# One set of row transposes in another bank, and pieces of the TensorE order moved

**Trace summary.** One profiled execution on the slowest core, in us unless ns is written; L12 is line 12 of the kernel. 1 busy time (PEld: TensorE's weight loads), 2 busy tenths in 40 slices (PEclk: granted clock), 3 DMA queues, 4 the chain that ended last, 5 costly groups with the idle time before them and its releaser, 6 DMA issues.

```text
span 2412.3 us, 55277 instructions
## 1 busy us (share of the span) xinstructions
PE 2348.3 (97%) x21224; PEld 1325.7 (55%) x21224; DVE 1978.4 (82%) x4007; ACT 1267.8 (53%) x2281; POOL 281.7 (12%) x390
## 2 busy tenths in 40 slices
PE   8989999999999999999999999999999999998998
PEld 4545555555555555555555555555555555555554
DVE  6778887888888888888888888888878888778776
ACT  4545555555555555555555555555555555555443
POOL 0001111011111011111011110111110111101221
PEclk9999999999999999999999999999999999999999
DMA  6322323323323323323323233233233232332231
GB/s 207 89 70 74 107 71 90 94 76 98 98 66 98 96 72 107 83 79 94 89 86 103 70 95 94 74 100 94 67 101 91 76 107 71 90 76 58 72 102 49
DMA packets 160277, 213.11 MB, mean 88 GB/s; under 512 B 19376, under 2 KB 119824, under 8 KB 156048
## 3 DMA queue, kind: packets, MB, share of 16 engines
q1 hardware_dynamic: 159440, 208.53, 31.1%
q10 hardware_dynamic: 576, 1.05, 0.1%
HBM read 73.19 MB, written 33.55 MB: 44 GB/s over the span
## 4 chain that ended last, share of the span: by engine, by line
PE 76%; DVE 15%; issue 5%; ACT 2%; SPq 0%; DMA 0%; DVEq 0%; POOL 0%; POOLq 0%; ACTq 0%
PE bank_a L459 21%; PE bank_y L459 20%; PE bank_x L459 14%; PE bank_kf L524 4%; DVE q_feat_lo L841 3%; PE bank_qf L578 3%; DVE k_feat_lo L834 3%; PE kv_ps L550 2%; PE bank_nm L607 2%; PE bank_x L624 2%; PE bank_x L486 1%; PE kv_ps L556 1%; PE bank_a L486 1%; DVE stats L786 1%; PE bank_nm L612 1%
## 5 line engine op out<-in xcount | busy, mean ns | idle before, releaser
L694 ACT ACTIVATE k_feat<-bank_kf 128x512 f32<-128x512 f32 x512 | 305.7, 597 | 215.7 <-PE bank_kf L524 181.6
L704 ACT ACTIVATE q_feat<-bank_qf 128x512 f32<-128x512 f32 x512 | 304.9, 596 | 168.8 <-PE bank_qf L578 168.4
L834 DVE TENSOR_TENSOR k_feat_lo<-k_feat 128x512 bf16<-128x512 f32 x512 | 364.8, 718 | 14.9 <-ACT k_feat L694 14.5
L841 DVE TENSOR_TENSOR q_feat_lo<-q_feat 128x512 bf16<-128x512 f32 x512 | 351.6, 694 | 16.6 <-ACT q_feat L704 14.0
L985 POOL TENSOR_TENSOR rstd<-mean_var,minus_half 128x1 f32<-128x1 f32 x128 | 70.5, 551 | 1660.0 <-DVE mean_var L917 1660.0
L974 POOL TENSOR_TENSOR rows<-rows,bias_out 128x512 f32<-128x512 f32 x128 | 166.1, 1309 | 453.8 <-DMA rows<-x 448.3
L524 PE MATMUL bank_kf<-omega_s,stack_k 98*128 98x128 f16 x1920 | 186.1, 219 | 3.5 <-ACT k_feat L694 3.0
L550 PE MATMUL kv_ps<-v_both,k_feat 128*128 128x65 f16 (+1 forms) x2048 | 181.1, 190 | 6.7 <-DVE k_feat_lo L834 6.6
L578 PE MATMUL bank_qf<-stack_q,omega_s 98*128 98x256 f16 x960 | 184.0, 273 | 2.1 <-ACT q_feat L704 1.2
L524 PEld LDWEIGHTS bank_kf<-omega_s,stack_k 98*128 98x128 f16 x1920 | 138.1, 97 | 85.2 <-issue 23.7
L556 PE MATMUL kv_ps<-v_both,k_feat_lo 128*128 128x33 f16 x2048 | 182.6, 179 | 0.0
(11 more groups left out here) (206 smaller groups left out, 5117.1 us busy)
## 6 DMA issues: line engine op xcount, KB each, us to landing
rows<-x SPq DMA_DIRECT2D x128, 256.0 KB, 2.9
out<-rows SPq DMA_DIRECT2D x128, 256.0 KB, 2.1
xt_f<-xt SPq DMA_DIRECT2D x31, 1024.0 KB, 5.1
stack_k<-t_hi_k SPq DMA_DIRECT2D x240, 128.0 KB, 2.4
stack_q<-t_hi_q SPq DMA_DIRECT2D x240, 128.0 KB, 2.4
stack_k<-t_lo_k SPq DMA_DIRECT2D x120, 128.0 KB, 2.4
stack_q<-t_lo_q SPq DMA_DIRECT2D x120, 128.0 KB, 2.4
stack_q<-t_hi_k SPq DMA_DIRECT2D x16, 128.0 KB, 2.5
```

The source lines that it names most:

```text
L694: nc.scalar.activation(k_feat[:, i % 2, :], bank_kf[:, :], ACT.Exp, scale=1.0 / WS).then_inc(S["k_exp"], 1)
L704: nc.scalar.activation(q_feat[:, 2 * pair:2 * pair + 2, :], bank_qf[:, :].rearrange("p (e n) -> p e n", e=2), ACT.Exp, scale=1.0 / WS).the ...
L834: v.tensor_tensor(k_feat_lo[:, u, :], k_feat[:, u, :], k_feat_hi[:, u, :], ALU.subtract).then_inc(S["kfl"], 1)
L841: v.tensor_tensor(q_feat_lo[:, at, :], q_feat[:, at, :], q_feat_hi[:, at, :], ALU.subtract).then_inc(S["qfl"], 1)
```

**Starting point.**

| what | value |
|---|---|
| median of 3 runs | 2414.25 us |
| profiled execution, its own time | 2414.13 us |
| span in the profile | 2412.3 us |
| TensorE (PE) busy | 2348.3 us, 97% |
| VectorE (DVE) busy | 1978.4 us, 82% |
| ScalarE (ACT) busy | 1267.8 us, 53% |
| GpSimd (POOL) busy | 281.7 us, 12% |

**Task.**

```python
def feature_map(t, omega):                       # t (b, 16 heads, n, 32), omega (32, 128)
    return exp(t @ omega - 0.5 * sum(t * t, -1))
q, k, v = split(x @ Wqkv + bqkv, 3)              # each to 16 heads of 32
q_, k_ = feature_map(q), feature_map(k)
num = q_ @ (k_.T @ v)                            # per batch and head
den = q_ @ sum(k_, over n)
attn = (num / (den + 1e-6)) @ Wout + bout
x = layernorm(x + attn)
pooled = x.reshape(..., 8, 64).sum(-2)
x = layernorm(x + x @ weight.T + pooled @ disha)
```

**Patch.** The transposes YT0 go to bank_nm instead of bank_x, and NM4, the bank's next user, waits for their low part. In ORDER, YT3' stands ahead of KFIN0', NM0 stands behind the first half of QP2 and Z2', and KF4 stands before QF13 instead of behind the first half of QP3. In ORDER_FIRST, used for the one chunk with the first queries, QP2 and QP3 each stand one place earlier and VP1 and VP2 one later, and XS and the four XL are spread earlier.

```diff
--- before.py
+++ after.py
@@ -63,9 +63,9 @@
 ORDER = """
 KP0. KF7' Z0' KP0 QN' KF8' KV6' FF1'. KV7' FF1' AT2' KF9' KV8' KP1. NM6' Z1' KP1 KF10' NM7' WO2'. KV9'
 WO2' QF0 KF11' KP2. KV10' AT3' KP2 KF12' KV11' QP0. QF1 QP0 WO3'. KV12' QF2 KF13' WO3' YT2' KP3. KF14'
-QF3 KP3 KV13' QF4 KF15' QP1. KV14' QF5 KN QF6 QP1 FF2'. QF7 KV15' FF2' KFIN0' VP0. YT3' KFIN1' VP0 NM0 QP2. Z2'
+QF3 KP3 KV13' QF4 KF15' QP1. KV14' QF5 KN QF6 QP1 FF2'. QF7 KV15' FF2' YT3' KFIN0' VP0. KFIN1' VP0 QP2. Z2' NM0
 QP2 FF3'. NM1 FF3' VP1. AT0 NM2 Z3' KF0 VP1 QF8 NM3 WO0. KF1 QF9 WO0 KV0 KF2 VP2. AT1 KV1 QF10 VP2 QF11
-KF3 WO1. QF12 YT0 KV2 QF13 WO1 QF14 QP3. KF4 QF15 XS QP3 KV3 XL0 VP3. VP3 KV4 NM4 XL1 FF0. KF5 YT1 XL2 FF0 XL3 NM5 KV5 KF6
+KF3 WO1. QF12 YT0 KV2 KF4 QF13 WO1 QF14 QP3. QF15 XS QP3 KV3 XL0 VP3. VP3 KV4 NM4 XL1 FF0. KF5 YT1 XL2 FF0 XL3 NM5 KV5 KF6
 """
 
 ORDER_0 = """
@@ -80,8 +80,8 @@
 
 ORDER_FIRST = """
 KP0. KF2' KV0' KP0 KF3' KV1' KP1. KF4' KV2' KP1 KF5' KV3' KP2. KF6' KV4' KP2 KF7' KV5' KP3. KF8' KV6' KP3 KF9' KV7'
-WM QP0. KF10' KV8' QP0 KF11' KV9' KN QP1. KF12' KV10' QP1 KF13' KV11' WE0 VP0. KF14' KV12' VP0 KF15' KV13' WE1 VP1.
-KV14' VP1 KV15' WE2 QP2. QP2 KF0 WE3 VP2. KF1 VP2 KF2 KV0 QP3. KF3 KV1 QP3 KF4 KV2 XS XL0 VP3. KF5 XL1 KV3 VP3 XL2 KF6 KV4 XL3 KV5
+WM QP0. KF10' KV8' QP0 KF11' KV9' KN QP1. KF12' KV10' QP1 KF13' KV11' WE0 VP0. KF14' KV12' VP0 KF15' KV13' WE1 QP2.
+KV14' QP2 KV15' WE2 VP1. VP1 KF0 WE3 QP3. KF1 QP3 KF2 KV0 VP2. XS KF3 KV1 VP2 XL0 KF4 KV2 VP3. XL1 KF5 KV3 VP3 XL2 KF6 KV4 XL3 KV5
 """
 
 ORDER_LAST = """
@@ -241,7 +241,7 @@
                 return kv_ps[1] if i % 2 and (alone(b, c) or i == 3) else bank_a
             if alone(b, c) and kind in ("AT", "YT"):
                 return kv_ps[0]
-            if (kind, i) in (("AT", 3), ("YT", 2)) or CPB * b + c == CPB * B - 1 and (kind, i) in (("AT", 2), ("YT", 3)):
+            if (kind, i) in (("AT", 3), ("YT", 0), ("YT", 2)) or CPB * b + c == CPB * B - 1 and (kind, i) in (("AT", 2), ("YT", 3)):
                 return bank_nm
             return bank_y if kind in ("WO", "FF") else bank_x
 
@@ -596,6 +596,8 @@
                         wait(pe, "nm_sum", 8 * j + i)
                         if i == 0 and j > 0:
                             wait(pe, "yt_lo_done", TPC * j - 1)
+                        if i == 4:
+                            wait(pe, "yt_lo_done", TPC * j + 1)
                         if j == LAST_Q - 1 and i == 6:
                             wait(pe, "at_lo_done", TPC * j + 3)
                     for hl in range(8):
```

**Forecast.** The prediction took TensorE, 97% busy, to bound the kernel: 15.3 + 1.8 + 1.5 - 3 = 15.6 us gained, so 2414.25 us falls to about 2398.7. It predicted 2399 us, range 2394 to 2408 us.

**Effect.** Run time went down by 0.61%.

The changed kernel takes 2401.26 us, the median of 5 runs (2397.70 to 2401.59), against 2414.48 us of the kernel before on the same chip (2412.14 to 2416.56, 5 runs). The ratio is 0.9939 with a 95% interval of 0.9928 to 0.9951: 13.2 us less, in the predicted range, 2.3 us above the predicted 2399 us.

What follows compares the result with a forecast made beforehand.

Steps and rivals of the forecast that it cites:

- TensorE bounds the kernel, and only its idle gaps can give time: Where the change acts, TensorE is busy 97% of the span at granted clock 1.00, so only idle gaps give time.
- Putting YT0 into the other bank removes QP3's 15.3 us of waiting: QP3's 27 waits behind yt_lo in bank_x, between 250 and 2200 us, go with YT0 in bank_nm: 15.3 us gained.
- 3 us come back as waits on VectorE: TensorE arrives up to 1.4 us earlier at VectorE, 82% busy; waits for k_feat_lo or NM sums give back 3 us.
- Moving NM0 behind half a projection keeps 1.8 us: Wait before NM0 once in four chunks, 3.6 us in six: about half kept, 1.8 us, as NM1 follows sooner.
- The first chunk gives 1.5 us: In the first chunk with queries, the new order recovers perhaps 1.5 of 6.8 us waited on k_feat_lo and k_feat.
- the other side: QP3's 15.3 us merely move to k_feat_lo and NM1, 0.7 us in each of 28 chunks: 2418 us; no separate chance.

**Why the prediction was right in time and sign, and wrong in its main step.**

(QP3 is the last query projection of a chunk, QF13 and KF4 feature maps, AT and YT transposes, NM the numerators, KV the key-value sums; a prime marks a piece of the chunk before. A low part is what VectorE makes from a bank by its second read.)

The cause of the outcome: the kernel before loses its time to VectorE's unbroken stretch of 29 us, which starts at AT0's low part in every chunk of 73.39 us. YT0's low part starts 13.3 us into it, and QP3 waited for that. TensorE's part from QP3's start to the next AT0 was therefore added in full, and TensorE's idle time ahead of QP3 was room for other work. The change used this twice over: KF4's 0.22 us moved from behind QP3 into that room (from AT0's low part to QP3 14.04 us before and 14.06 us with KF4 moved, from QP3 to the next 59.02 and 58.80 us), and QP3 was freed from the bank (13.37 and 59.53 us). Either gives more than half of the 6.9 us that the changed kernel gains in 25 steady chunks (4.1 and 6.6 us in their traces), and the two do not add. With KF4's move alone the kernel took 2408.21 us (7.0 us less), with the bank alone 2405.50 us (8.9 us less), with all the orders and the old bank 2401.06 us, and with everything 2401.26 us. The other large piece is the order of the first chunk with queries, 4.1 us alone (2410.27 us), of which the traces show 2.7 us to be the order's own; another 1.7 us in them is a stretch at half the granted clock that was missing from one trace and present in the other.

Point by point:

- *TensorE bounds the kernel, and only its idle gaps can give time.* Right: 97% and then 98% busy with the same instructions. It was half of the story, since what ends the gaps is VectorE at 82%. The listed gap at QP3 was three quarters of the 20.1 us listed between 250 and 2200 us, not nearly all.
- *Putting YT0 into the other bank removes QP3's 15.3 us of waiting.* The wait went, the time did not follow. The bank alone gave 8.9 us, and on top of the new orders it gave nothing (2401.06 us without it, 2401.26 us with it). This is the step that failed: the whole listed wait was counted as gain and credited to the bank, and the moved KF4 got no term in the sum. By starts, the bank alone freed QP3 of 18.9 us over 26 chunks and 11.8 us of that came back behind it. The total came near by luck: the sum had 14.1 us for the 28 steady chunks (15.3 + 1.8 - 3) where 6.9 us were gained in 25 of them, and 1.5 us elsewhere where 6.3 us were. On the need of such a wait at all, the Trainium skill (PSUM — Partial Sum Buffer, PSUM bank collisions raise a hardware error) says that two engines at once on the same bank and the same 32 partitions raise an error, and that semaphores should guard PSUM by these, or more simply by bank. The kernel does the simple form, and the traces show its cost, 27 waits of QP3 where YT0 shared its bank and none where it did not; what happens without the wait no run here shows.
- *3 us come back as waits on VectorE.* Right in mechanism, too small. The bank alone left 15.3 - 8.9 = 6.4 us of the listed wait ungained, and by starts it is more: in the changed kernel KV6', AT2', NM4 and KV5 together are 19.2 us late over 26 chunks, against 1.5 us at AT2' before. With VectorE's four subtractions for the low part of x cut to a quarter of their columns, behind QP3, the changed kernel took 2387.41 us, 13.9 us less, and KV6', AT2' and KV5 were late by 1.4 us together instead of 13.9: so their lateness is VectorE's. That NM4's is too was not shown in this way. The same cut in the kernel before gave 4.1 us (2411.15 us), as QP3 still waited there.
- *Moving NM0 behind half a projection keeps 1.8 us.* Right that the wait moves on to NM1, whether half was kept is not settled: the list has 3.6 us at NM0 before and 4.7 us at NM1 after, since VectorE's sum of NM0 is due at NM1 half a projection sooner. By starts, which count the full delay, the two places and the projection behind NM0 have 6.4 us before and 5.3 us after, 1.1 us kept. With NM0 and YT3' put back the kernel took 2402.03 us, 0.8 us more, which is within the measurement.
- *The first chunk gives 1.5 us.* Right in sign, mis-sized: it gave 4.1 us alone. Of the 6.8 us listed there, 4.9 us remained (k_feat_lo 2.9 us, k_feat 2.0 us), 1.9 us less, and at its end, the first NM0, the kernel with this order alone was 2.7 us ahead. The next 1.7 us in the traces were the granted clock: the trace of the kernel before has 0.58 from 181 to 185 us, where that of the new order alone has 1.00 behind its NM0. The prediction had no term for it, and whether the order has a part in it stays open.
- *The range and the other side.* 2401.3 us lay within 2394 to 2408. The feared case, all of the wait moved on, was half true: most of it did move on (11.8 of 18.9 us with the bank alone), and 7.1 us did not.

VectorE's cost per operation fits this. Its 128x512 subtractions take 0.68 us each in the traces, median, and start 0.60 us apart where they stand back to back; cut to 128 columns they took 0.28 us, median. The Trainium skill (VectorE: DVE Perf Modes, The TRN2 errata) gives an fp32 tensor_tensor add of N elements (N+151)/0.96 ns, so 691 ns at 512 and, as an estimate for these subtractions, 291 ns at 128; the traces agree with the first to 2% and with the second to 3%.

What stays open: the orders with the old bank gain 13.4 us, and KF4 (7.0) with the first chunk (4.1) make 11.1. The other 2.3 us would be NM0 and YT3' in the old bank, where by starts NM0, NM1 and the projection between have 4.1 us of delay against 6.4 us in the kernel before; that pair was not run by itself on the kernel before. Or they are scatter: the kernel with KF4 alone spread over 12.6 us in 11 runs, and the number of stretches at a granted clock of 0.50 outside the steady chunks differs from trace to trace. The lighter VectorE gave the kernel before 4.1 us where at most 1.5 us had been expected; its trace shows 3.3 us of it in 26 steady chunks.

**What to carry to other kernels.**

A wait that ends on another engine's queue is a deadline of that queue, not only a fault of a shared buffer. Ask first how long that engine has worked without a pause: work of the waiting engine ahead of the deadline is free as long as it fits into the wait, so a piece moved in front of it gains about as much as it is long (here 5.1 us behind QP3 in 26 chunks for 0.22 us each), with no bank or buffer changed. And before counting a removed wait as gain, follow the same queue on to the next places where it is needed; here, with the bank alone, 11.8 of 18.9 us were due again within 19 us.

**What was not expected of the hardware.**

Delays that the list of waits does not show can make up most of the loss. A start 0.19 us late (AT2' of the changed kernel, 1.06 us behind the start of the four matmuls in front, against 0.87 us with less work of VectorE) is not listed: the modelled end of those matmuls reaches to 0.04 us before the late start, and the shortest wait listed is 0.15 us. In 26 chunks the delays of four pieces summed to 19.2 us, while the whole list of PE from 250 to 2200 us held 8.1 us, over half of it at other pieces. Starts compared with the same pair of instructions in another kernel showed them.

The granted clock of TensorE fell to 0.50 for 3.4 us at a time, each time before 220 us or behind 2200 us. Behind the first NM0 it did so in four of nine traces, and in the kernel before the projection there took 1.7 us longer for it, its matmuls standing up to 0.43 us apart where they otherwise stand 0.22 us apart. A difference between two single traces can hold such a stretch that the change has nothing to do with; the clock of each stretch has to be read first.
